# Attention with a post-norm expert layer: routing steps moved within the turn, a product split in two, batch loops written out

**Profiler page.** How to read it: one execution, slowest core, us unless ns; L and a number is a source line. 1 busy time by engine, 2 the same in 40 slices (tenths; PEclk the granted TensorE clock), 3 DMA queues, 4 the chain that set the end, 5 groups by cost and what they waited for, 6 DMA issues and landing times. The chain is left out here.

```text
span 3486.5 us, 57165 instructions
## 1 busy us (share of the span) xinstructions
PE 3214.8 (92%) x17154; PEld 2546.8 (73%) x17154; DVE 2489.2 (71%) x3749; ACT 1950.5 (56%) x3427; POOL 1313.0 (38%) x2153
## 2 busy tenths in 40 slices
PE   8999995899999999999999997859999999999998
PEld 6888883567667776767767675648888878888876
DVE  6767775799899898989999896325555555555544
ACT  2222223788788787878788785314444444444434
POOL 0000000026666666666666666642222222222222
PEclk9999996999999999999999999989999999999999
DMA  6666666456566665656566565236777777777775
GB/s 247 223 228 224 223 227 174 113 139 176 156 164 161 158 168 156 168 153 175 156 164 162 158 167 168 95 99 193 213 207 210 208 210 217 210 206 218 215 247 205
DMA packets 339104, 641.55 MB, mean 184 GB/s; under 512 B 39008, under 2 KB 137888, under 8 KB 335024
## 3 DMA queue, kind: packets, MB, share of 16 engines
q1 hardware_dynamic: 301152, 574.51, 53.8%
q0 software_dynamic: 34112, 47.45, 7.5%
q10 hardware_dynamic: 3600, 16.78, 1.2%
HBM read 422.90 MB, written 215.94 MB: 183 GB/s over the span
## 5 line engine op out<-in xcount | busy, mean ns | idle before, releaser
L987 DVE TENSOR_REDUCE att_neg_max<-att_ps_s 128x1 f32<-128x1024 f32 x512 | 599.9, 1213 | 54.5 <-PE att_ps_s L760 54.3
L877 ACT ACTIVATE sh_plain_room<-att_ps_s,att_neg_max 128x1024 f32<-128x1024 f32 x512 | 570.2, 1115 | 120.0 <-DVE att_neg_max L987 96.8
L760 PE MATMUL att_ps_s<-sh_room 64*128 64x512 f32 x3072 | 439.6, 419 | 73.3 <-ACT sh_plain_room L877 38.7
L1075 POOL DMA_INDIRECT slots<-att_entry,att_slot x384 | 394.6, 1028 | 155.0 <-issue 99.9
L760 PEld LDWEIGHTS att_ps_s<-sh_room 64*128 64x128 f32 x3072 | 285.9, 190 | 184.1 <-issue 143.2
L86 PE MATMUL exp_ps_ab<-sh_room 128*128 128x512 f32 x792 | 322.9, 408 | 13.7 <-DVE exp_z L220 8.6
L923 DVE SCALAR_TENSOR_TENSOR sh_plain_room<-sh_plain_room,att_weight 128x1024 f32<-128x1024 f32 x256 | 326.3, 1275 | 0.0
L716 PE MATMUL att_ps_t<-att_ident,sh_plain_room 128*128 128x128 f32 x2048 | 296.4, 279 | 27.7 <-ACT sh_room L815 18.7
L1598 POOL DMA_INDIRECT total<-exp_ye,exp_rows x64 | 107.4, 1679 | 555.8 <-ACT exp_ye L1467 442.4
L88 PE MATMUL exp_ps_ab<-sh_room 128*128 128x512 f32 x792 | 311.3, 393 | 0.0
L87 PE MATMUL exp_ps_ab<-sh_room 128*128 128x512 f32 x792 | 310.8, 392 | 0.0
(11 more groups left out here) (279 smaller groups left out, 7984.2 us busy)
## 6 DMA issues: line engine op xcount, KB each, us to landing
sh_plain_room<-in_w_t SPq DMA_DIRECT2D x64, 1408.0 KB, 6.3
sh_room<-k_parts SPq DMA_DIRECT2D x260, 256.0 KB, 5.3
sh_room<-v_parts SPq DMA_DIRECT2D x64, 1024.0 KB
sh_room<-q_parts SPq DMA_DIRECT2D x260, 128.0 KB, 4.8
v_parts<-proj_v_out SPq DMA_DIRECT2D x64, 512.0 KB, 3.3
x_parts<-att_x_t SPq DMA_DIRECT2D x64, 512.0 KB, 2.9
sh_plain_room<-in_w_t SPq DMA_DIRECT2D x64, 512.0 KB, 4.3
sh_room<-x_parts SPq DMA_DIRECT2D x15, 2048.0 KB, 12.7
```

Source lines behind the costliest of these rows:

```text
L760: last = nc.tensor.matmul(ps_s[s][:, cols], q_buf[q % 2][rows, q_part, q_cols], k_buf[q % 2][rows, k_part, cols], start=m == 0, stop=m == 2)
L877: nc.scalar.activation(prob[s][i][:], ps_s[s][:], ACT.Exp, bias=neg_max[:, s, i : i + 1], accum_out=total).then_inc(exp_done[s], 1)
L987: nc.vector.tensor_reduce(neg_max[:, s, i : i + 1], ps_s[s][:], AX.X, ALU.max, negate=True).then_inc(max_done[s], 1)
L1075: nc.gpsimd.indirect_dma_start(slots, bass.IndirectOffsetOnAxis(ap=slot[four][:, c : c + 1], axis=0), entry[four][:, c, :], None, bounds_c ...
```

**Timings so far.**

- median of three runs: 3486.84 us (3482.38 to 3492.18)
- profiled execution: 3488.26 us, its span 3486.5 us
- PE, DVE, ACT, POOL busy over the span: 92%, 71%, 56%, 38%
- PE, DVE, ACT busy in the stretch 950 to 1300 us (attention): 329.6, 320.1, 277.9 of 350 us
- clock granted to TensorE, mean: 0.978

**Computes.**

```python
scores = einsum('bhts', q, k) / SCALING            # 8 half heads
probs = softmax(scores).reshape(b, H, 2, t, t)
attn = einsum((probs[:, :, 0] - lam * probs[:, :, 1]), v)   # 4 heads of 128
attn = attn * rsqrt(mean(attn * attn) + EPS) * subln_weight
x1 = layernorm(x + attn.reshape(b, t, e) @ wout.T)
scores = softmax(x1 @ gate_w.T); gate_vals, idx = top_k(scores, 6)
pos = cumsum(onehot(idx), axis=0) - 1 at idx        # place in the expert's list
buf[expert, pos] = token                            # dropped past 128
out = layernorm(x1 + experts(x1[buf]) * gate_vals + shared(x1))
```

**Modification.** The copy of the logits and places out of PSUM stands between the two row maxima of a tile's first turn, no longer behind them. The sum that gives each token's place moves from the first turn to the end of the fourth turn before it (`SLOT` 36 to 35). The mask's running sum moves ahead of the comparison in the fourth turn, the gate values behind the place sum. The norm's statistics move from the end of the second turn to the third. The routing exponential moves on ScalarE from between the second turn's exponentials to the end of the first turn. The output product of twelve matmuls is cut: three ahead of the turn's transposes, nine behind. The loops over batches are written out on five engines, and with that the waits have constants for values; the load of queries and keys of the batch that would follow the last is left out.

```diff
--- before.py
+++ after.py
@@ -442,7 +442,7 @@
     STEPS = QUADS * QT
-    DIFF, TURN, LOW, VALUE, BACK, SQUARE, OUT, GATE, ROUTE, HIT, PLACE, SLOT = 1, 2, 3, 6, 9, 10, 24, 28, 30, 31, 32, 36
+    DIFF, TURN, LOW, VALUE, BACK, SQUARE, OUT, GATE, ROUTE, HIT, PLACE, SLOT = 1, 2, 3, 6, 9, 10, 24, 28, 30, 31, 32, 35
     VALUE_TILES = [(0, 1, 2, 3), (4, 5, 6), (7,)]
@@ -639,7 +639,7 @@
-            if not isinstance(value, int) or value > 0:
+            if value > 0:
                 eng.wait_ge(sem, value)
@@ -662,11 +662,10 @@
                     nb, nq = (b, q + 1) if q + 1 < QUADS else (b + 1, 0)
-                    if not isinstance(nb, int) and nq == 0:
-                        nb = nb % BATCH
-                    wait_past(sp, s_done[1], STEPS * b + QT * q)
-                    sp.sem_inc(held, 1)
-                    load_qk(sp, nb, nq)
+                    if nb < BATCH:
+                        wait_past(sp, s_done[1], STEPS * b + QT * q)
+                        sp.sem_inc(held, 1)
+                        load_qk(sp, nb, nq)
                 if live(mode, jl, 0) and t == 2:
@@ -706,6 +705,8 @@
                     pe_turn_x1(pe, b, jl)
+                if piece == 1 and live(mode, jl, OUT):
+                    pe_product(pe, b, jl, 0, 1)
                 if live(mode, jl, TURN):
@@ -718,7 +719,7 @@
                 if piece == 1 and live(mode, jl, OUT):
-                    pe_product(pe, b, jl)
+                    pe_product(pe, b, jl, 1, KD)
                 if piece == BACK % QT and live(mode, jl, BACK):
@@ -769,13 +770,14 @@
-        def pe_product(pe, b, jl):
+        def pe_product(pe, b, jl, first, end):
             n, _, _ = tile(b, jl, OUT)
...
             pe.wait_ge(at_lo_done, n + 1)
-            for e in range(KD):
+            for e in range(first, end):
                 last = split_product(nc, ps_m[:], (heads_t[0][:, e, :], heads_t[1][:, e, :]), (wo[0][:, e, :], wo[1][:, e, :]), e == 0, e == KD - 1)
-            last.then_inc(y_done, 1)
+            if end == KD:
+                last.then_inc(y_done, 1)
@@ -823,13 +825,8 @@
                 if live(mode, jl, 0):
-                    exp(act, b, jl, 0)
-                if piece == 1 and live(mode, jl, GATE):
-                    act.wait_ge(lmax_done, n)
-                    wait_past(act, route_step, ROUTE_STEPS * (n - 1))
-                    nc.scalar.activation(score_exp[:], routed[:, LOGITS], ACT.Exp, bias=logit_max[:], accum_out=score_sum[:]).then_inc(score_done, 1)
-                if live(mode, jl, 0):
-                    exp(act, b, jl, 1)
+                    for s in range(2):
+                        exp(act, b, jl, s)
                 if piece == 3 and live(mode, jl, OUT):
@@ -855,6 +852,10 @@
                     nc.scalar.activation(square_junk[:], raw[:, par, t, h, :], ACT.Square, scale=VD**-0.5, accum_out=squares[:, par, t, h : h + 1]).then_inc(square_done, 1)
+                if piece == 0 and live(mode, jl, GATE):
+                    act.wait_ge(lmax_done, n)
+                    wait_past(act, route_step, ROUTE_STEPS * (n - 1))
+                    nc.scalar.activation(score_exp[:], routed[:, LOGITS], ACT.Exp, bias=logit_max[:], accum_out=score_sum[:]).then_inc(score_done, 1)
                 if piece == 2 and live(mode, jl, OUT):
@@ -893,20 +894,20 @@
                 if piece == 2 and live(mode, jl, OUT):
+                    dve.wait_ge(sum_done, n + 1)
+                    nc.vector.bn_stats(stats[:], summed[:]).then_inc(stats_done, 1)
                     dve.wait_ge(stats_done, n + 1)
...
                     row_max(dve, b, jl, 0)
-                    row_max(dve, b, jl, 1)
-                if piece == 0 and live(mode, jl, SLOT):
-                    dve.wait_ge(hit_pos_done, tile(b, jl, SLOT)[0] + 2)
-                    nc.vector.tensor_reduce(pos_k[:], hit_pos[:], AX.X, ALU.add).then_inc(pos_k_done, 1)
                 if piece == 0 and live(mode, jl, GATE):
...
                     read_last_positions(dve)
+                if live(mode, jl, 0):
+                    row_max(dve, b, jl, 1)
                 if piece == 2 and live(mode, jl, ROUTE):
@@ -926,24 +927,26 @@
                     nc.vector.reciprocal(score_inv[:], score_sum[:]).then_inc(route_step, 1)
+                if piece == 3 and live(mode, jl, PLACE):
+                    see_mask(dve)
                 if piece == 3 and live(mode, jl, HIT):
                     dve_hit(dve, b, jl)
-                    h, at, _ = tile(b, jl, HIT)
-                    dve.wait_ge(route_step, ROUTE_STEPS * h + 3)
-                    dve.wait_ge(entry_free, h + 1)
-                    nc.vector.tensor_scalar(entry[at % QT][:, :, 1], top_val[:, 0:TOPK], score_inv[:], None, ALU.mult).then_inc(route_step, 1)
                 if piece == 1 and live(mode, jl, OUT):
...
                     nc.vector.tensor_tensor(summed[:], ps_m[:], x_in[k % 2][:], ALU.add).then_inc(sum_done, 1)
-                    dve.wait_ge(sum_done, n + 1)
-                    nc.vector.bn_stats(stats[:], summed[:]).then_inc(stats_done, 1)
                 if piece == 3 and live(mode, jl, OUT):
...
                     nc.vector.tensor_tensor(x1_t[:, 1], ps_m[:].rearrange("p (h t) -> p h t", t=P), x1_t[:, 0].bitcast(F32), ALU.subtract).then_inc(xt_lo_done, 1)
-                if piece == 3 and live(mode, jl, PLACE):
-                    see_mask(dve)
+                if piece == 3 and live(mode, jl, SLOT):
+                    dve.wait_ge(hit_pos_done, tile(b, jl, SLOT)[0] + 2)
+                    nc.vector.tensor_reduce(pos_k[:], hit_pos[:], AX.X, ALU.add).then_inc(pos_k_done, 1)
+                if piece == 3 and live(mode, jl, HIT):
+                    h, at, _ = tile(b, jl, HIT)
+                    dve.wait_ge(route_step, ROUTE_STEPS * h + 3)
+                    dve.wait_ge(entry_free, h + 1)
+                    nc.vector.tensor_scalar(entry[at % QT][:, :, 1], top_val[:, 0:TOPK], score_inv[:], None, ALU.mult).then_inc(route_step, 1)
                 if mode == "last":
@@ -1004,7 +1007,6 @@
                 n = TILES * b + k
-                early = n if isinstance(b, int) else TILES
                 pool.wait_ge(mv_done, n + 1)
@@ -1013,7 +1015,7 @@
                 nc.gpsimd.tensor_tensor(shift[:], neg_mean[:], rstd[:], ALU.mult).then_inc(ln_done, 1)
-                if early >= QT:
+                if n >= QT:
@@ -1022,17 +1024,17 @@
                     pool_norm(pool, n + 1, 0, 0, STEPS * (b + 1) + QT * (HEADS - 1))
-                if early >= 1:
+                if n >= 1:
                     pool_choose(pool, n - 1, (k - 1) % 2)
-                if early >= 2:
+                if n >= 2:
                     pool_scatter(pool, n - 2, k - 2)
-                if early >= 1:
+                if n >= 1:
                     pool_hit_pos(pool, n - 1)
...
             pool.wait_ge(hit_step, HIT_STEPS * (n + 1))
-            pool.wait_ge(pos_k_done, n + 1)
+            wait_past(pool, pos_k_done, n)
             nc.gpsimd.tensor_tensor(hit_pos[:], hit[:], routed[:, POS].unsqueeze(1).to_broadcast([P, TOPK, EXPERTS]), ALU.mult).then_inc(hit_pos_done, 1)
@@ -1052,7 +1054,7 @@
             pool.wait_ge(chosen_done, n + 1)
-            pool.wait_ge(pos_k_done, n + 2)
+            pool.wait_ge(pos_k_done, n + 1)
             pool.sem_inc(held, 1)
@@ -1094,14 +1096,14 @@
                 sp_turns(sp, 0, "first")
-                with sp.Fori(1, BATCH) as b:
+                for b in range(1, BATCH):
                     sp_turns(sp, b, "steady")
...
                 load_experts(sp)
-                sp.wait_ge(qk_in[0], DMA * LOADS_QK * (BATCH * QUADS // 2 + 1))
+                sp.wait_ge(qk_in[0], DMA * LOADS_QK * BATCH * QUADS // 2)
                 sp.wait_ge(pads_out, 3 * DMA)
@@ -1117,7 +1119,7 @@
                 pe_turns(pe, 0, "first")
-                with pe.Fori(1, BATCH) as b:
+                for b in range(1, BATCH):
                     pe_turns(pe, b, "steady")
@@ -1128,7 +1130,7 @@
                 act_turns(act, 0, "first")
-                with act.Fori(1, BATCH) as b:
+                for b in range(1, BATCH):
                     act_turns(act, b, "steady")
@@ -1157,7 +1159,7 @@
                 dve_turns(dve, 0, "first")
-                with dve.Fori(1, BATCH) as b:
+                for b in range(1, BATCH):
                     dve_turns(dve, b, "steady")
@@ -1186,7 +1188,7 @@
                 pool_tiles(pool, 0, False)
-                with pool.Fori(1, BATCH - 1) as b:
+                for b in range(1, BATCH - 1):
                     pool_tiles(pool, b, False)
...
                 pool_choose(pool, TILES_ALL - 1, (TILES_ALL - 1) % 2)
```

**Effect.** The edit hardly moved the run time (+0.29%).

The change made the kernel slower by 0.3%: 3496.99 us (3490.61 to 3503.04) against 3485.77 us, ratio 1.0029, 95% interval 1.0021 to 1.0037. In a stretch of attention VectorE is busier and TensorE less busy than before (320.1 and 329.6 of 350 us there). The columns are the busy times of the engines. From the start of the first row maximum to that of the last the profiled execution took 1570.5 us, before 1561.7; behind it 1363.7 against 1359.7, within what this rest, the experts' stage in the main, took in the ten profiled executions of this case (1356.7 to 1365.6).

The account below looks back on a forecast made before the run. The prediction took attention to be bound by waits between VectorE and TensorE, both nearly fully busy. Its terms, -17 (loops) + 0 (copy) + 12 (position sum) - 12 (cut product, statistics), gave -17 us: 3470 us, range 3432 to 3506.

Parts of the forecast that it names:

- The loops over batches written out: Attention's batch loops: seven boundaries at 2.4 us, where every engine stops, go away; -17 us, counted as the surest term.
- The copy between the maxima: First turn: frees TensorE's 0.66 us wait but puts the second exponential 0.35 us later, so the wait changes name; about 0.
- The position sum: Moved from first to fourth turn: the next turn's first maximum comes later, charged 0.2 us x 60 tiles; +12 us.
- Cut product and statistics: Three products fill TensorE's mid-transpose wait, statistics leave the subtraction's way: together 0.2 us x 60 tiles; -12 us.
- its strongest rival: First turn: sum and copy delay the second exponential 0.8 us, 0.2 us returns; 3506 us; "slower" had 0.24.
- Its other rival: TensorE's 0.66 us a tile wait for the logits' copy is won in full; 3435 us; no chance of its own.

**Why the prediction was wrong.**

The main cause of the outcome is the copy of the logits between the two row maxima. With it alone put back behind them the changed kernel takes 3479.2 us instead of 3497.0 (ratios to the kernel before 0.9985 and 1.0029, that is 15 us), and the first of the four turns beside each tile of 128 tokens is 5.73 us instead of 6.05: 0.32 us x 60 tiles = 19 us. That turns a gain into a loss. Forecast was 3470 us; measured was 3497 us, 0.3% slower than before, inside the stated range of 3432 to 3506 us but on its other side, where "slower" and "within 0.3%" had a chance of 0.24 each.

**The loops over batches written out, forecast -17 us: right, a little smaller.** Written out alone they took the kernel to 3471.0 us, ratio 0.9966, or -12 us. Seven boundaries at the 2.4 us that the waits show were a fair estimate. The Trainium skill ("Runtime: NRT & Kernel Launch", section "Instruction fetch mechanics") states that a taken branch may break the sequential fetch of instructions and is a reason to unroll; the waits without a cause of 2.4 us at each boundary, and their absence from the written-out kernel, agree with it, though no run separates the fetch from the branch itself.

**The copy between the maxima, forecast 0: this is the step that failed.** The reasoning saw that TensorE's wait of 0.66 us for the copy would only change its name, since the scores wait for the second exponential, and stopped there. It asked what TensorE wins and not what VectorE loses. Behind the second maximum VectorE has ScalarE's 1.1 us of exponential and 1.0 us of copy (the high part of the transposed difference) to wait for, before it can subtract the high part. In the changed kernel with the copy behind, the high part is ready 4.48 us after the turn's first maximum starts, and VectorE still waits 0.20 us for it: the copy of 0.33 us stood in that gap for nothing. Ahead of the maximum it moves the exponential, the high-part copy (ready at 4.81) and VectorE's subtraction by 0.33 us each, and the wait grows from 0.20 to 0.49 us a tile.

How much of it is paid depends on what else stands in the gap. With the position sum in the first turn too, VectorE reaches the subtraction at 4.70 us, behind the high part; there the copy's move adds only 0.17 us to the turn (5.89 to 6.06). The times say more than that: 3466.7 to 3487.7 us in the changed kernel with the sum put back, and 3471.0 to 3497.1 us (25 us by the ratios) in the kernel before with written-out loops, where the whole tile grew by 0.23 us in the mean, or some 14 us. That the copy costs is shown in all three pairs; the size beyond what the turns show is open.

**The position sum, forecast +12 us: right in direction, and near.** It costs 6 us by the ratios, 9 by the times, when the copy stands between the maxima (1.0012 to 1.0029), and 11 us when it stands behind (0.9953 to 0.9985). The fourth turn grows by 0.44 us (5.77 to 6.21), almost the sum's whole 0.46 us in sequence. The first turn gives back 0.16 us with the copy behind (5.89 to 5.73) and nothing with the copy between (6.06 and 6.05), because the sum too had stood in the gap behind the second maximum. GpSimd starts its part sooner for it; that goes with VectorE's small weight op being prolonged in two turns (the second turn is 6.93 us against 6.63), and eleven waits of an exponential for GpSimd's norm between 770 and 1900 us, 1.2 us each, are gone. So the median tile is 0.61 us longer, the mean only 0.31. That is still 19 us where the runs say 6 to 9: the two profiled executions lie 18 us apart, one near the slow end of its kernel's runs and one at the fast end.

**Cut product and statistics, forecast -12 us: wrong, about nothing.** The term was to take away the 0.24 us wait in the middle of the second turn's transposes. It did, but a wait of the same length stands in the third turn instead: 11.0 us in 46 turns between 770 and 1900 us, before and after. With the product in one piece both are there, 21.8 us in 91, and yet the changed kernel took 3495.3 us, ratio 1.0031 against 1.0029, with every turn as long. What VectorE waits less for the product with the cut (27.3 us instead of 30.8 in 45 tiles), its weight op behind it takes longer, 0.52 us instead of 0.44, since it ends with GpSimd's op either way. With the first turn in the old order and all else of the change kept, the kernel took 3466.7 us, ratio 0.9953, and 0.9966 for the loops alone: the intervals overlap, so the rest gives 0 to 5 us. Which of the small moves brings the third turn's wait no run tells.

The sum as it came out: -12 (loops), 0 to -5 (the rest), +26 for the order of the first turn and the sum (0.9953 to 1.0029), of which the copy is 15 to 19. The prediction named this course as its strongest rival, with 3506 us: copy and sum pass through with 0.8 us a tile, 0.2 us comes back, and 0.6 us is left. From the kernel with the old order of the first turn to the changed one the median tile grew by 0.78 us (23.93 to 24.71) and the mean tile by 0.51. Its other rival, TensorE's 0.66 us won in full, would by its own numbers be 3430 us and not 3435.

**What to carry to other kernels.**

Where two engines hand work to and fro, place a small step by the gap it fills: behind the op that starts the other engine's long chain it can be free, ahead of it it can be paid in full (0 and 0.32 us of a 0.33 us step here), even if the engine's own total is the same. The gap holds only so much: with two small steps in it, of 0.33 and 0.46 us, 0.16 us of them was paid. When a wait would vanish, follow what the move delays on the engine that feeds the longest chain, not only what it frees. And a reordering shifts the phase of a third engine: look at every op's mean duration, not only at the waits, before a result is explained.

**What the hardware showed.**

- A VectorE op with two SBUF inputs can stand still while GpSimd works on SBUF, and the profile counts that as busy time, not as a wait: the 128x1 op took up to 0.75 us instead of 0.22, the 128x1024 op 2.18 instead of 1.27. With the position sum and the copy of the logits swapped behind the second maximum, the 128x1024 op took over 1.4 us in 109 of 256 turns and the kernel 1.8% longer (3530.6 against 3466.7 us). The 128x1 op as a tensor_scalar with two scalar columns took 273 ns in every turn, with GpSimd at work or not.
- At a loop boundary VectorE stood for 2.4 us and TensorE for up to 2.0 us without anything to wait for; seven boundaries written out gave 12 us.
